# Exponential graph stages: GpSimd's square root ahead of the weights' low part in odd iterations, its constant factor moved to VectorE

## The diff under test

GpSimd no longer multiplies the variance by 384/383. It takes the root of the plain variance, and VectorE multiplies the root by the square root of 384/383 where it makes the denominator; the 1e-3 that stood there moves to the operation that adds 1e-10 to the sum. In odd iterations GpSimd's root stands ahead of the low part of the exponential weights, in even ones behind it, as before.

```diff
             @block.gpsimd
             def _(pool):
+                def weights_lo(K, c):
+                    if is_live(K, c - 1):
+                        pool.wait_ge(S("eT_hi"), T("eT_hi", K, c - 1))
+                        pool.tensor_tensor(eTs[1][:, (c - 1) % 2], ea[:, :], eTs[0][:, (c - 1) % 2].bitcast(fp32), ALU.subtract).then_inc(S("eT_lo"), 1)
+
+                def deviation(K, c):
+                    if is_live(K, c - 2):
+                        pool.wait_ge(S("agg"), T("agg", K, c - 2))
+                        pool.tensor_tensor(col(c, SD), col(c, AG + 1), core.scalar(SQRT), ALU.pow).then_inc(S("sigma"), 1)
...
-                    if is_live(K, c - 1):
-                        pool.wait_ge(S("eT_hi"), T("eT_hi", K, c - 1))
-                        pool.tensor_tensor(eTs[1][:, (c - 1) % 2], ea[:, :], eTs[0][:, (c - 1) % 2].bitcast(fp32), ALU.subtract).then_inc(S("eT_lo"), 1)
-                    if is_live(K, c - 2):
-
-                        pool.wait_ge(S("agg"), T("agg", K, c - 2))
-                        pool.tensor_tensor(col(c, VE), col(c, AG + 1), core.scalar(UNBIASED), ALU.mult).then_inc(S("var1"), 1)
-                        pool.wait_ge(S("var1"), T("var1", K, c - 2))
-                        pool.tensor_tensor(col(c, SD), col(c, VE), core.scalar(SQRT), ALU.pow).then_inc(S("sigma"), 1)
+                    if c % 2 == 1:
+                        deviation(K, c)
+                        weights_lo(K, c)
+                    else:
+                        weights_lo(K, c)
+                        deviation(K, c)
...
                 def ctx_moments(K, c):
-                        dve.tensor_scalar(col(c, RS), bC[c % 2][:, D:D + 1], 1e-10, None, ALU.add).then_inc(S("rsum"), 1)
+                        dve.tensor_scalar(col(c, RS), bC[c % 2][:, D:D + 1], 1e-10, 1e-3, ALU.add, ALU.mult).then_inc(S("rsum"), 1)
...
-                        dve.scalar_tensor_tensor(col(c, DEN), col(c, RS), 1e-3, col(c, SD), op0=ALU.mult, op1=ALU.add)\
+                        dve.scalar_tensor_tensor(col(c, DEN), col(c, SD), (D / (D - 1)) ** 0.5, col(c, RS), op0=ALU.mult, op1=ALU.add)\
```

More of the change, by code:

```diff
@@ L591, in exp_gnn @@
         sm = sb("sm", [128, 2, 32])
-        ST, AG, RS, VE, SD, DEN, Q, NQ = 0, 6, 8, 9, 10, 11, 12, 13
+        ST, AG, RS, SD, DEN, Q, NQ = 0, 6, 8, 10, 11, 12, 13
         ST2, AG2, VE2, RSTD2, NMR2 = 16, 22, 24, 25, 26
```

## What the kernel has to compute

```python
def _layer_norm(z, a, b, eps=0.001):
    mu = jnp.mean(z, axis=-1, keepdims=True)
    sigma = jnp.std(z, axis=-1, keepdims=True, ddof=1)      # divides by 384 - 1
    return (z - mu) / (sigma + eps) * a + b
for l in range(L):                                          # L = 2
    m_left  = jnp.einsum('bsh,oh->bso', h, W_left[l])
    m_right = jnp.einsum('bsh,oh->bso', h, W_right[l])
    u_left  = jnp.einsum('bih,bjh->bij', h, m_left) / temper
    u_right = jnp.einsum('bih,bjh->bij', h, m_right) / temper
    u = u_left * adj_tri + u_left * diag_mask + u_right * jnp.swapaxes(adj_tri, 1, 2)
    delta_exp_u = jnp.exp(u) * adj
    attention = delta_exp_u / (jnp.sum(delta_exp_u, axis=2, keepdims=True) + 1e-10)
    h_lin = jnp.einsum('bsh,oh->bso', h, W_lin[l]) + b_lin[l]
    ctx = jnp.matmul(attention, h_lin)
    h = jax.nn.relu(_layer_norm(ctx, ln_a[l], ln_b[l]))
...
x = _layernorm(x + _L2_gnn_ref(x, adj, ...), axis=-1)
```

## Baseline

| | before |
|---|---|
| time, median of 3 runs (lowest to highest) | 3140.44 us (3139.67 to 3143.48) |
| the profiled execution's own time | 3142.52 us |
| its span | 3140.8 us |
| mean granted TensorE clock | 0.969 |
| busy, share of the span: TensorE, VectorE, ScalarE, GpSimd | 93%, 78%, 53%, 73% |
| first exponential stage, 1320 to 1400 us: busy us TensorE, VectorE, ScalarE, GpSimd | 78.48, 55.05, 33.70, 60.67 |
| closing exponential stage, 1860 to 1940 us: the same | 72.84, 62.44, 36.19, 65.65 |

### Its profile

The page is one execution under the profiler, slowest core; times in us unless marked ns, Lnnn a source line. Parts: engine busy times, 40 slices in busy tenths (PEclk is TensorE's granted clock), DMA queues, the critical chain, the costliest instruction groups (busy, mean ns, idle before and its releaser), DMA issues. The chain is left out here.

```text
span 3140.8 us, 77925 instructions
## 1 busy us (share of the span) xinstructions
PE 2911.3 (93%) x21504; PEld 2831.6 (90%) x21504; DVE 2450.8 (78%) x7049; ACT 1675.1 (53%) x4632; POOL 2296.9 (73%) x3234
## 2 busy tenths in 40 slices
PE   8999995999999987999995998995999997999998
PEld 8999994999999976999985888985999997999998
DVE  7999994777777764666674777775788887899998
ACT  4555554878878872444442444443444444455554
POOL 5777784888888884777774888886566666677777
PEclk9999997999999998999997999998999999999999
DMA  5333332222222213333323444442322221433332
GB/s 159 95 93 93 93 76 70 64 63 67 63 62 67 63 45 79 80 79 79 76 57 89 101 94 95 97 94 57 88 65 64 64 65 50 89 93 93 93 92 74
DMA packets 745377, 249.60 MB, mean 79 GB/s; under 512 B 603458, under 2 KB 742722, under 8 KB 745154
## 3 DMA queue, kind: packets, MB, share of 16 engines
q1 hardware_dynamic: 745284, 248.48, 32.6%
HBM read 172.79 MB, written 75.50 MB: 79 GB/s over the span
## 5 line engine op out<-in xcount | busy, mean ns | idle before, releaser
L242 PE MATMUL bank<-w_lo,xTh 128*128 128x384 f32 x2304 | 778.2, 338 | 0.0
L243 PE MATMUL bank<-w_hi,xTl 128*128 128x384 f32 x2304 | 777.2, 337 | 0.0
L241 PE MATMUL bank<-w_hi,xTh 128*128 128x384 f32 x2304 | 776.6, 337 | 0.0
L241 PE MATMUL bank<-xTh,w_hi 128*128 128x256 f32 x1728 | 497.6, 288 | 44.3 <-POOL xTl L751 42.2
L243 PE MATMUL bank<-xTh,w_lo 128*128 128x256 f32 x1728 | 491.8, 285 | 0.0
L242 PE MATMUL bank<-xTl,w_hi 128*128 128x256 f32 x1728 | 491.7, 285 | 0.0
L241 PEld LDWEIGHTS bank<-w_hi,xTh 128*128 128x128 f32 x2304 | 437.1, 190 | 0.0
L242 PEld LDWEIGHTS bank<-w_lo,xTh 128*128 128x128 f32 x2304 | 436.1, 189 | 0.0
L243 PEld LDWEIGHTS bank<-w_hi,xTl 128*128 128x128 f32 x2304 | 436.1, 189 | 0.0
L241 PEld LDWEIGHTS bank<-xTh,w_hi 128*128 128x128 f32 x1728 | 334.5, 194 | 45.9 <-issue 43.4
L407 ACT ACTIVATE t<-z,sm 128x384 f32<-128x384 f32 x192 | 136.3, 710 | 426.2 <-DVE sm L528 426.2
(11 more groups left out here) (161 smaller groups left out, 8174.3 us busy)
## 6 DMA issues: line engine op xcount, KB each, us to landing
x<-scratch SPq DMA_DIRECT2D x1024, 48.0 KB, 2.3
scratch<-o SPq DMA_DIRECT2D x192, 192.0 KB, 2.3
res<-scratch SPq DMA_DIRECT2D x192, 192.0 KB, 2.4
adj<-adj SPq DMA_DIRECT2D x384, 64.0 KB, 2.0
scratch<-y SPq DMA_DIRECT2D x128, 192.0 KB, 1.9
x<-x SPq DMA_DIRECT2D x256, 48.0 KB, 2.3
res<-x SPq DMA_DIRECT2D x64, 192.0 KB, 2.4
x<-scratch SPq DMA_DIRECT2D x64, 192.0 KB, 3.1
```

The costliest lines, as they stand in the source:

```text
L241: pe.matmul(out, lhs[0], rhs[0], start=first, stop=False)
L242: pe.matmul(out, lhs[0], rhs[1], start=False, stop=False)
L243: return pe.matmul(out, lhs[1], rhs[0], start=False, stop=last)
```

## A guess before measuring

It took TensorE to bound the first exponential stage and VectorE the closing one. Three quarters of a 35 us ceiling, 26 us, from the closing stage and nothing to 3 us from the first gave 3114 us, range 3098 to 3133.

## Measured

New time over old: 0.9877, so faster.

The changed kernel takes 3102.61 us (median of 4 runs, 3101.70 to 3103.54) against 3141.01 us before (median of 4 runs, 3139.67 to 3143.48): 38.4 us less, a ratio of 0.9877 with a 95% interval of 0.9860 to 0.9894. That is faster, inside the range given, and half again as large a gain as the 26 us forecast.

What follows compares the result with a forecast made beforehand.

Steps and rivals of the forecast that it cites:

- the wait: Closing exponential stage: VectorE, the pacemaker, idles 41.3 us in 28 pieces for GpSimd's root; at most that comes off its chain.
- ceiling of 35 us: Closing stage: TensorE going from 526 to 575 matmuls in 80 us, over 410 us; some three quarters expected, 26 us.
- The first stage: First exponential stage: TensorE's already, busy 78.48 of 80 us with 575 matmuls, so it gives nothing to 3 us.
- The moved multiply: Closing stage: with root first and multiply gone, odd iterations lose a 1.3 us wait; even ones get the root 0.3 us earlier.
- The weights' low part: GpSimd, odd iteration of the closing stage: put off by about nothing, since it waits for ScalarE anyway.
- the feared cost of the order: Odd iterations: root first delays the weights' low part, TensorE waits 0.3 us in each of 64, giving 3160 us; slower: 0.04.

## Afterwards

### Why the forecast had the direction and the range right and the size too small

The main cause of the 38.4 us: the square root reaches VectorE earlier, in both exponential stages. Root, VectorE's denominator, ScalarE's scaled copy `t`, GpSimd's gain and the next root form a cycle; what stands on GpSimd ahead of the root lengthens it, and what stands behind the root doesn't. The numbers that show it: with nothing changed but the multiply by 384/383 moved from ahead of the root to VectorE, the kernel took 3115.5 us, 25.3 us less; with the whole change and the multiply put back on GpSimd behind the root, 3102.0 us; with the whole change, 3102.6 us. So it isn't GpSimd's load that counts. The time for four graphs, from one bias matmul to the fourth after it, in loops from the fourth to the last but one of each stage, with the lowest and the highest where they differ:

| us for four graphs | first exponential stage | closing exponential stage |
|---|---|---|
| before | 27.3 to 27.4 | 30.0 to 30.3 |
| order changed, multiply still ahead of the root | 27.1 | 29.0 to 29.2 |
| multiply moved, order as before | 26.3 to 26.4 | 29.4 to 29.7 |
| both | 26.45 | 28.4 to 28.6, then 28.6 to 29.1 |
| both, residual's loads left out | 26.45 | 28.4 to 28.6 |

**The closing stage: the wait was the right one.** The forecast said that VectorE paces this stage, and that its wait for the root (41.3 us between 1760 and 2170 us) was idle time on its chain. From 1740 to 2130 us that wait fell from 39.7 to 3.6 us, and the stage from 474.7 to 455.0 us. The order is the larger part here: alone it took 17.1 us off the stage, the moved multiply alone 7.6. That VectorE alone is the pacemaker isn't shown: the chain runs over three engines, and only about half of the wait that went came off the stage.

**Its size was a little high: 26 us forecast, 19.7 measured (some 23 with the passage before it).** The forecast took three quarters of a ceiling of 35 us. That ceiling was itself low, as it counted 410 of the stage's 475 us and took for full a rate that wasn't full. Expected were uneven waits and the wait for ScalarE's high part of h, and that one stayed (30.7 and 30.3 us). Not expected was SyncE. It issues eleven transfers for a graph. Its timeline in the changed kernel:

```profile
1972.46 0.35 SPq L630 DMA_DIRECT2D res<-scratch  x1
...
1979.50 0.35 SPq L630 DMA_DIRECT2D res<-scratch  x1
1980.11 0.36 SPq L633 DMA_DIRECT2D scratch<-o  x1
1980.73 2.92 SPq L260 DMA_DIRECT2D x<-scratch  x4
```

The eleven issues from 1972.46 to 1979.50 us follow each other without a pause and take 7.04 us, the four for x some 0.8 us each. With the branch at the end of SyncE's loop, four graphs take its queue 28.8 us, more than the 28.4 us that the other engines need. VectorE began to wait for x, 19.0 us in all. With the residual's loads left out from the fifth graph on these waits were gone, four graphs took 28.4 us throughout, and the kernel 3099.2 us, 3.4 us less. That run took the loads' traffic away too, but SyncE's other issues were no shorter for that (0.58 us for a load of x in both kernels). The Trainium skill, "Perfetto Trace Analysis", section "What 'DMA-bound' means", names the issuing engine's sequencer as one of the things that can bind. The trace agrees: the sequencer has no pause while the DMA engines' mean share is only 0.44.

**The first stage: this step was wrong.** The forecast called it TensorE's already, since TensorE was busy for 78.48 of 80 us, took its 575 matmuls in 80 us for the ceiling, and gave the stage 0 to 3 us. It gave 13.2, and the passage to the closing stage 3.6 more. Full is 595 matmuls and 80.00 us. A share of 98% was the sign of small, regular waits:

```profile
PE bank L241 <- DVE gl L800: 6.6, 26, 0.3
```

That is TensorE's waiting list between 1250 and 1600 us before: once in each pair of graphs, up to 0.3 us, for VectorE's low part of g. The pace was set by GpSimd, whose one idle time in the stage was for `t`. GpSimd's timeline before, two starts one loop of four graphs apart:

```profile
1334.88 1.02 POOL L771 TENSOR_TENSOR t<-t,gain 128x384 f32<-128x384 f32 x1 [1.44 <-ACT t L726]
...
1362.21 1.02 POOL L771 TENSOR_TENSOR t<-t,gain 128x384 f32<-128x384 f32 x1 [1.44 <-ACT t L726]
```

The loop took 27.33 us. Four multiplies of 0.27 us (0.19 us of work and the step to the root) are 1.08 us. With the multiply moved and nothing else:

```profile
1335.91 1.02 POOL L774 TENSOR_TENSOR t<-t,gain 128x384 f32<-128x384 f32 x1 [1.44 <-ACT t L726]
...
1362.27 1.01 POOL L774 TENSOR_TENSOR t<-t,gain 128x384 f32<-128x384 f32 x1 [1.44 <-ACT t L726]
```

The loop took 26.36 us, 0.97 us less, and TensorE was never idle. That is TensorE's true floor, and the full change, at 26.45 us, gets no more.

**The moved multiply was priced at next to nothing, and was worth 15 to 25 us.** The forecast looked at an odd iteration of the closing stage and said of the multiply only that the root would come 0.3 us earlier in even ones. Alone it made the kernel 3115.5 us, 25.3 us faster, and on top of the order it still brought 15.4 us; the order alone made it 3118.0 us, 22.7 us faster. Together they give 38.4 us and not 48. About half of the shortfall is in the first stage, where TensorE's floor stops both; in the closing stage, where the kernel with both and without the residual's loads keeps four graphs at 28.4 us, they add up, and the other half is mostly what SyncE's queue costs once the stage is faster.

**The weights' low part.** The forecast said that it would be put off by about nothing. In the changed kernel TensorE doesn't wait for it in the first stage. With the multiply kept ahead of the root it waits 13 times between 1250 and 1600 us, 3.0 us in all, and the order alone then brings that stage only 4.4 us. So the feared cost of the order exists, and the moved multiply hides it.

The two misses, 6 us too much in the closing stage and 10 to 13 us too little in the first, partly cancelled. Had the closing stage given its 26 us, the four parts would have come to 44 us, and 3097 us lies below the range of 3098 to 3133. That the time is inside the range is in part luck.

### What to carry to other kernels

A stage in which TensorE is busy 98% of the time isn't shown to be at its ceiling: look for short waits that come back in every iteration, and find the engine whose only idle time is for the round trip of its own result. On such a cycle a tiny operation that stands ahead of the result that others wait for can cost nearly its full time in every iteration (here 0.97 of 1.08 us in the first stage, some 0.7 of 1.08 in the closing one), and nothing if it stands behind. When a stage gets faster, count what the DMA-issuing queue needs for an iteration; it may be the next limit, and moving an issue to a compute engine can cost more than it frees (here 13 us).

### What the runs showed of the hardware

- An operation on 128x1 elements is not cheap on GpSimd: the root takes 0.55 us, and the multiply 0.19 us and, with its hand-over, 0.27 us. On VectorE the factor cost nothing visible as a second operation of an instruction that was there.
- VectorE and GpSimd delay each other by how they meet. VectorE's `y`, the same operation on 128x384 elements, takes 0.54 us where GpSimd's low part of x starts well after it (1980.39 and 1980.83 us) and 1.37 to 1.38 us where it starts just after GpSimd's low part of x (at 1844.06 and 1843.98 us in the changed kernel); it then ended at 1845.44 us, 0.43 us after GpSimd's operation. The denominator took 0.31 to 0.38 us instead of 0.16 where GpSimd's weights' low part ran beside it, and ended within 0.02 us of that operation's end each time. The Trainium skill, "SBUF — State Buffer", section "Who interferes with whom", calls the port pair that the two share an exclusive lock; the `y` and the denominators that end only after GpSimd's operation agree with it.
- A 192 KB load issued by ScalarE kept its next activation back by 0.44 us where the loop's branch followed it, and by 0.08 us where none did, though the issue itself takes 0.34 us and lies wholly beneath the activation before it.
- From one start to the next, SyncE's issues of 48 KB loads take 0.8 to 0.9 us each, those of 16, 64 and 192 KB 0.4 to 0.6 us; eleven filled 7.04 us with no pause.
